# Attention batches without a runtime loop, and half of a batch's head transposes moved between its first score heads

**Profiler page.** How to read it: one execution, slowest core, us unless ns; L and a number is a source line. 1 busy time by engine, 2 the same in 40 slices (tenths; PEclk the granted TensorE clock), 3 DMA queues, 4 the chain that set the end, 5 groups by cost and what they waited for, 6 DMA issues and landing times.

```text
span 972.6 us, 20067 instructions
## 1 busy us (share of the span) xinstructions
PE 844.5 (87%) x6688; PEld 754.4 (78%) x6688; DVE 656.2 (67%) x2335; ACT 502.9 (52%) x1091; POOL 285.3 (29%) x282
## 2 busy tenths in 40 slices
PE   5879999999989999998998999976178999998980
PEld 3868988977887887796897787764168999998980
DVE  4877668677667857857866766753237777787654
ACT  3435365365356456355546535633036767676651
POOL 5520400330230231041042033010314565655541
PEclk9878999999999999999999999977578999999995
DMA  9000000000000000000000000030146677789846
GB/s 274 1 1 1 13 2 24 13 2 13 22 1 6 18 11 2 23 11 2 22 12 1 23 12 0 12 142 12 40 120 186 201 220 214 216 230 338 234 56 183
DMA packets 40159, 70.88 MB, mean 73 GB/s; under 512 B 10946, under 2 KB 35138, under 8 KB 37122
## 3 DMA queue, kind: packets, MB, share of 16 engines
q1 hardware_dynamic: 29074, 57.39, 17.5%
q0 software_dynamic: 9856, 12.13, 6.6%
q10 hardware_dynamic: 1152, 0.49, 0.3%
HBM read 55.25 MB, written 14.81 MB: 72 GB/s over the span
## 4 chain that ended last, share of the span: by engine, by line
PE 53%; issue 14%; DMA 14%; DVE 13%; POOL 3%; ACT 2%; DVEq 0%; SPq 0%; POOLq 0%; another core or an unknown queue 0%; ACTq 0%
PE ps L575 41%; DMA expert_rows<-yo,slot_of 11%; PE ps L668 6%; PE ps L705 3%; DVE ps L1400 2%; DVE ps L1403 2%; POOL expert_rows L552 1%; DVE negm L1403 1%; PE ps L601 1%; DVE negm L1400 1%; POOL xg L541 1%; DMA w_ukv_raw<-in_w_ukv 1%; PE ps L610 1%; DMA xg<-x_normalised,slot_of 1%; PE ps L805 1%
## 5 line engine op out<-in xcount | busy, mean ns | idle before, releaser
L1094 ACT ACTIVATE ex<-ps 128x384 f32<-128x384 f32 x256 | 125.9, 497 | 135.9 <-PE ps L575 124.6
L575 PE MATMUL ps<-qt,kt 128*128 128x256 f32 (+1 forms) x768 | 164.7, 325 | 8.9 <-issue 6.5
L505 POOL TENSOR_TENSOR tok<-tok,swp 128x256 f32<-128x256 f32 x128 | 97.3, 760 | 218.7 <-DVE swp L1355 217.7
L1400 DVE CUSTOM_DVE_ANT_0 ps<-ps,mask 128x128 f32<-128x128 f32 x256 | 76.4, 298 | 76.2 <-PE ps L575 42.8
L575 PEld LDWEIGHTS ps<-qt,kt 128*128 128x128 f32 x768 | 109.2, 193 | 17.6 <-issue 11.2
L1403 DVE CUSTOM_DVE_ANT_0 ps<-ps,mask 128x256 f32<-128x256 f32 x256 | 119.2, 466 | 0.1
L1234 DVE TENSOR_TENSOR wel<-raw,weh 128x768 fp32r<-128x768 f32 x92 | 88.2, 958 | 36.8 <-ACT weh L962 36.2
L552 POOL DMA_INDIRECT expert_rows<-yo,slot_of x46 | 77.7, 1689 | 109.2 <-DMA expert_rows<-yo,slot_of 56.2
L575 PE MATMUL ps<-wh,xth 128*128 128x320 f32 (+2 forms) x352 | 95.8, 354 | 5.2 <-DVE wl L1234 2.8
L1351 DVE TENSOR_TENSOR tok<-ps,cos_t 128x320 f32<-128x320 f32 x128 | 62.8, 491 | 53.1 <-PE ps L575 46.5
L962 ACT ACTIVATE qt<-ps 128x512 f32<-128x512 f32 (+1 forms) x96 | 57.1, 595 | 61.8 <-PE ps L668 60.5
(11 more groups left out here) (164 smaller groups left out, 1979.2 us busy)
## 6 DMA issues: line engine op xcount, KB each, us to landing
raw<-in_w_experts SPq DMA_DIRECT2D x23, 1536.0 KB
mla_branch<-s_b SPq DMA_DIRECT2D x8, 256.0 KB, 2.1
expert_rows<-xn SPq DMA_DIRECT2D x8, 256.0 KB, 2.2
x_normalised<-otk SPq DMA_DIRECT2D x8, 256.0 KB, 2.1
xr<-in_x SPq DMA_DIRECT2D x1, 2048.0 KB
s_tok<-mla_branch SPq DMA_DIRECT2D x1, 2048.0 KB
w_cols_raw<-in_w_cols SPq DMA_DIRECT2D x1, 1792.0 KB, 15.9
x<-expert_rows SPq DMA_DIRECT2D x3, 512.0 KB, 5.1
```

The lines of the kernel that those rows point to most:

```text
L505: nc.gpsimd.tensor_tensor(t, t, swp[:, n % 2, :, :], ALU.add).then_inc(tokd, 1)
L575: return nc.tensor.matmul(o, a, m, start=start, stop=stop, skip_group_check=True, **k)
L1094: nc.scalar.activation(ex[:, h % (2 * G), :], ps[4 + h % 2][:, P:4 * P], ACT.Exp, scale=scale).then_inc(ex_, 1)
L1400: nc.vector.tensor_tensor_reduce(out=o[:, 0:P], in0=o[:, 0:P], in1=mask2[:, 1, :], scale=-1.0, scalar=-2.0 * BIG, op0=ALU.add, op1=ALU.min ...
```

**Starting point.**

| what | value |
|---|---|
| time, median of 3 | 972.46 us |
| profiled execution's own time, and its span | 974.47 us, 972.6 us |
| PE matmul busy | 844.5 us (87%) |
| DVE busy | 656.2 us (67%) |
| ACT busy | 502.9 us (52%) |
| PE share of the chain that ended last | 53% |
| DVE share of that chain | 13% |

**Computes.**

```python
x = L0_attn_x                                   # (8, 256, 256)
xn = _layernorm(x)
# latent attention, 16 heads, per head 16 plain + 64 rotary columns
c_q, c_kv = xn @ w_dq.T, xn @ w_dkv.T
q = concat([c_q @ w_uq.T, rope(c_q @ w_qr.T)]); k = concat([c_kv @ w_uk.T, rope(xn @ w_kr.T)])
s = softmax(causal(q k^T / sqrt(80))) @ (c_kv @ w_uv.T) @ w_out.T
# multi-head attention, 16 heads of 16 columns, then a top-2-of-8 mixture of experts
h = softmax(causal((r @ Wq.T)(r @ Wk.T)^T / 4)) @ (r @ Wv.T)     # r = rmsnorm(xn, w_ln1)
x2 = xn + h @ Wo.T
y = x2 + moe(rmsnorm(x2, w_ln2))                # 8 experts, top 2, silu(gate) * up, down
out = x + s * silu(y)
```

**Change tried.** The five `Fori` loops over batches 1 to 6 become Python loops, so all their instructions are written out with constant waits; the `nop` instructions that stood after some of DVE's and GpSimd's waits go. In P2 only groups 0 to 3 of the transposes stay; groups 4 and 5 follow head 0's scores in T1, and 6 and 7 follow head 1's, with ACT's copies after its exponentials 0 and 1. In T1 the raw multi-head scores go two heads behind the latent scores in place of one. The previous batch's `back` moves from after head 0 to after head 2, `project` from after head 3 to after head 4, and DVE's `normalise` comes ahead of its third odd-head copy in place of behind it.

```diff
-            with pe.Fori(1, last) as b:
+            for b in range(1, last):
                 batch(b, False, True)
...
+            def heads_across(b, u):
+                if u == 1:
+                    wait(pe, mte1, b + 1)
+                if u % 2 == 0 and u < 4:
+                    wait(pe, s2d, 4 * b + u + 2)
+                if u >= 3:
+                    wait(pe, t2e, 8 * b + u - 2)
+                    if (u - 3) % 2 == 0:
+                        wait(pe, t2o, 4 * b + (u - 3) // 2 + 1)
+                a = (qs, ks)[u % 2][:, u // 4, :, :].rearrange("p h c -> p (h c)").bitcast(F32)
+                for j in range(4):
+                    p0 = (4 * (u // 2 % 2) + j) * P
+                    i = nc.tensor.transpose(bank2(u)[:, j * P:(j + 1) * P], a[:, p0:p0 + P], idf[:, :])
+                i.then_inc(tr2, 1)
             def stage_p2(b, after):
                 max_t(b, negm1, mx1, mtr1)
-                for u in range(8):
...
+                for u in range(4):
+                    heads_across(b, u)
                     after.get(u, lambda: None)()
...
                     scores_t(h, ps[4 + h % 2]).then_inc(st, 1)
-                    if h > 0:
-                        max_head(h - 1)
+                    if h >= lag:
+                        max_head(h - lag)
                     if h >= G and h % G == G - 1:
                         values(h // G - 1)
                     after.get(h, lambda: None)()
-                max_head(H - 1)
+                for h in range(H - lag, H):
+                    max_head(h)
...
-                    after1 = {0: back, 3: project, 11: lambda: route_transpose(b - 1),
+                    after1 = {2: back, 4: project, 11: lambda: route_transpose(b - 1),
                               14: lambda: route_logits(b - 1)}
+                after1[0] = lambda: (heads_across(b, 4), heads_across(b, 5))
+                after1[1] = lambda: (heads_across(b, 6), heads_across(b, 7))
...
             def batch(b, first, more):              # ACT
-                stage_p2(b, {})
-                after = {1: lambda: keep_v2(b)}
+                stage_p2(b)
+                after = {3: lambda: keep_v2(b), 0: lambda: (heads_kept(b, 4), heads_kept(b, 5)),
+                         1: lambda: (heads_kept(b, 6), heads_kept(b, 7))}
                 if not first:
-                    after[0] = lambda: keep_back(b - 1, fb2, of2, o2)
+                    after[2] = lambda: keep_back(b - 1, fb2, of2, o2)
...
             def maxima(b, h, col, negm, md, mx):    # DVE
                 wait(dve, md, 16 * b + h + 1)
                 o = ps[2 + h % 2]
-                dve.nop(nofuse=True)
...
                 odd_heads(b, 1)
+                normalise()
                 odd_heads(b, 2)
-                normalise()
                 odd_heads(b, 3)
```

More of the change, by code:

```diff
@@ L410, in _ @@
             store_s(0)
-            with sp.Fori(1, last) as b:
+            for b in range(1, last):
                 row1(b)
@@ L516, in scatter_slots @@
                 pool.wait_ge(posd, r + 1)
-                pool.nop(nofuse=True)
                 for t in range(2):
@@ L524, in _ @@
             pool.wait_ge(s_slot, 16)
-            with pool.Fori(1, last) as b:
+            for b in range(1, last):
                 power2(b - 1)
@@ L735, in max2, with heads @@
                 return head
-            def heads(b, scores_t, st, ex_, exm, pv, ov_, v, before_h0, before_pv0, max_head, after):
+            def heads(b, scores_t, st, ex_, exm, pv, ov_, v, before_h0, before_pv0, max_head, lag, after):
                 before_h0()
@@ L783, in before_h0 @@
                     wait(pe, v1d, 2 * b + 2)
-                return heads(b, scores1, st1, ex1, exm1, pv1, ov1, v1, before_h0, lambda: wait(pe, x2d, b), max2(b), after)
+                return heads(b, scores1, st1, ex1, exm1, pv1, ov1, v1, before_h0, lambda: wait(pe, x2d, b), max2(b), 2, after)
             def stage_t2(b, max_head, after):
@@ L791, in stage_t2 @@
                 heads(b, scores2, st2, ex2, ex2, pv2, ov2, v2, before_h0, lambda: wait(pe, sd, b + 1), max_head,
-                      after)()
+                      1, after)()
             def next_mha(b):
@@ L1061, in keep_v2, with heads_kept, stage_p2 @@
                 i.then_inc(v2d, 1)
-            def stage_p2(b, after):
+            def heads_kept(b, u):
+                wait(act, tr2, 8 * b + u + 1)
+                t = slice(u // 4 * P, (u // 4 + 1) * P)
+                a = bank2(u)[:, :].rearrange("p (h t) -> p h t", h=4)
+                if u % 2 == 0:
+                    h0 = 8 * (u // 2 % 2)
+                    copy(qt2[0:ST, h0:h0 + 8:2, t], a[0:ST, :, :]).then_inc(t2e, 1)
+                else:
+                    copy(kt2[:, 4 * (u // 2 % 2):4 * (u // 2 % 2) + 4, t], a).then_inc(t2e, 1)
+            def stage_p2(b):
                 max_t1(b)
                 wait(act, st2, 16 * b)
[L1066 to L1076, removed]
+                for u in range(4):
+                    heads_kept(b, u)
             def exps(b, st, ex_, pv, ov_, pv_before, fa_before, scale, after):
@@ L1162, in _ @@
             batch(0, True, True)
-            with act.Fori(1, last) as b:
+            for b in range(1, last):
                 batch(b, False, True)
@@ L1595, in _ @@
             batch(0, True, True)
-            with dve.Fori(1, last) as b:
+            for b in range(1, last):
                 batch(b, False, True)
```

**Effect.** The edit cost 0.92% of the run time.

| | before | after |
|---|---|---|
| time, median of 10 runs | 972.96 us | 982.69 us (980.56 to 984.73) |
| ratio, 95% interval | | 1.0092 (1.0077 to 1.0108), 9 us slower |
| one loop batch, first instruction to first instruction | 78.40 us | 79.53 us |
| PE busy, whole span | 844.5 us | 844.3 us |
| DVE busy, whole span | 656.2 us | 656.6 us |

The forecast was 965.5 us. The work on the two busiest engines is unchanged to 0.4 us, so the loss is all waiting. It lies in attention: PE's transpose after the last multi-head maximum of batch 7 starts at 642.33 us before and at 651.68 us after, 9.35 us later.

The account below looks back on a forecast made before the run. PE was taken to bound P2 and T1, with DVE the second limit of T1. The forecast was 972.5 - 5 (T1 with P2) - 2 (written-out loops) = 965.5 us, 80% range 957 to 972.

Parts of the forecast that it names:

- What bounds the kernel: P2 and T1: PE is the bound, busy 4.95 of 5.30 and 23.46 of 24.40 us; DVE second in T1, 20.65 us.
- T1 with P2 shorter by 0.7 us a batch: P2 and T1: half of the idle and waiting time at stake is won, 5 us over seven batches.
- the 1.7 us at stake: P2 and T1, per batch: PE's idle 0.35 + 0.94 us plus the second projection's 0.39 us wait for `ohb`.
- scores in stock: T1, after the first maximum: raw scores two heads behind are ready ahead of DVE, so its small holes shrink.
- The first maximum 0.5 us later: Start of T1: moved transposes need ACT's last copy, four copies now between exponentials, delaying DVE's first maximum about 0.5 us.
- The side that I named for a slower kernel: T1: late maxima never recovered, two maxima behind the last scores, 0.5 us a batch, about 976 us; slower had chance 0.12.
- DVE closer to back to back: T1: after the late first maximum DVE runs with smaller holes; its largest before was 1.50 us, at the previous batch's projection.
- Written-out loops and nops worth 0.3 us a batch: Loop batches, from T2's 3.1 us idle: less register work and no backward jump, mostly hidden; 2 us in all.
- The idle time of P2: P2: PE idles 0.35 us per batch, counted among what the change could win.

**Why the prediction was wrong.**

**The main cause.** The change made the kernel 9 us slower (982.69 us against 972.96, ratio 1.0092) because T1's raw multi-head scores go two heads behind the latent ones. With everything else of the change kept and the raw scores one head behind again from head 2 on, the kernel took 966.33 us, ratio 0.9956: 13 us better than the change and 4 us better than the kernel before. Put alone into the kernel before, two heads behind made it 31 us slower (1003.45 us, ratio 1.0319), 14 us of that by batches 2.05 us longer and most of the rest by falls of the granted clock. The raw heads are the beat by which PE and DVE keep step, since raw head h waits for maximum h - 2. PE's other work stands at latent heads (first values at 7, the next batch's transposes at 10, the routing's at 11), DVE's side work that feeds it at maxima (residual after 4, copy of the batch after 7, scaling after 9). Two heads behind, PE comes to each of these places one raw head earlier, and the maximum that DVE does ahead of the side work need not be done yet. PE then stalls 0.63, 0.75 and 0.52 us in each full batch. And as PE runs its instructions in order, the raw scores that DVE needs next stand behind the stall: DVE's waits for raw scores in P2 and T1 grew from 3.3 to 4.8 us. The Trainium skill, "PSUM — Partial Sum Buffer", section "Engine vs sequencer instructions", says that matmuls start and complete in program order and that VectorE's queue is strict first in, first out. The trace agrees: after PE's 0.52 us wait for the routing's scaled rows, the transposes of these rows start at 325.34 us, the next raw scores follow them, and DVE waits 1.30 us.

That most of it is the order and not the lag's depth itself is shown by moving DVE's side work one head earlier, to match, with the raw scores still two heads behind: the kernel took 972.65 us (ratio 1.0001), P2 with T1 fell from 30.75 to 29.37 us, and the three stalls vanished. The second part is the tail: two maxima stand behind the last scores, so the routing's `ohb` is late and the second projection waits 0.77 us in place of 0.39. (With one head behind and the loops and nops out this wait is gone altogether; with the nops kept it is 0.39.) With the side work earlier and raw head 14 also put ahead of the last values, that wait was 0.56 us and the kernel took 969.48 us (ratio 0.9965), some 3.5 us better again.

**What bounds the kernel: right.** I had PE as the bound of P2 and T1 and DVE as the second limit that closes T1. PE's work in P2 and T1 is the same in both kernels (28.41 and 28.51 us busy), and only its idle time moved, from 1.29 to 2.24 us.

**T1 with P2 shorter by 0.7 us a batch: wrong, this is the step that failed.** (Half of the 1.7 us at stake is also 0.85 and not 0.7, which would have made the forecast 1 us lower.) From the batch's start to the projection that waits for `ohb` it is 31.91 us where it was 30.51 us, 1.40 us longer. I argued that with scores in stock DVE would run back to back. But each raw head waits for the maximum two before it, so the stock is at most two heads at either lag. What I missed beyond that stands in the kernel's code: the places where PE needs DVE's side work are counted in latent heads, DVE does that work counted in maxima, and the lag between the two is what changed.

**The first maximum 0.5 us later: right in size, but hidden, and not the main loss.** It starts 7.60 us after the batch's start. With only the loops written out and the nops out it starts at 7.03 us, so the rest of the change makes it 0.57 us later. Against the kernel before, 7.68 us, nothing shows, since the written-out code had brought it forward by 0.65 us. With raw scores one head behind again it still starts at 7.60 us, and the kernel is 13 us faster, so this delay is at most part of the other 4 us. The side that I named for a slower kernel had this late start and the two maxima behind the last scores, 0.5 us a batch in all; 1.40 us were measured. The two maxima were the smaller part of the loss: moving raw head 14 back was worth some 3.5 us against 9 us for the side work.

**DVE closer to back to back: wrong.** Its largest hole in T1, behind the previous batch's projection, was 1.50 us and is 1.55 us. The projection moved from head 3 to head 4 along with the lag, so it still stands between the same two raw heads.

**Written-out loops and nops worth 0.3 us a batch: right in direction, four times too small.** With these alone the kernel took 963.02 us, ratio 0.9913, and a batch 77.12 us in place of 78.40. I had put the backward jump under other engines' work, because PE starts a batch on DVE's last maximum. But DVE itself stands at the jump: its first copy of a batch started 2.28 us after the first transposes and starts 0.92 us after them in written-out loops with the nops kept, and PE waits for that copy 0.35 to 0.47 us in the loop and not at all in the written-out loops. Where the rest of the 0.9 us comes from is not shown; the waits on register values went together with the jump. Two instruction packets stand at that place in the loop kernel and none in the written-out one. The Trainium skill, "Runtime: NRT & Kernel Launch", section "Instruction fetch mechanics", says that a taken branch to a target outside the current window of two pages forces a DMA fetch of the target page before execution continues. The trace agrees, by the first of those packets, which falls between DVE's last maximum and its late copy; which engine it is for is not shown. Of the 1.28 us a batch, 0.9 us is the loops' and 0.4 us the nops', by batches in which the granted clock stays at 1.00. So this term was about 8 us and not 2. The rest of the change but the lag took back 4 of them, and the 13 us of raw scores two heads behind made the sum a loss of 9.

**The idle time of P2.** I counted its 0.35 us among what the change could win, half of it in the sum, with the transposes moved out of P2. It was PE's wait for DVE's first copy, and the written-out loops took it out with the transposes in their old place (5.30 of 5.30 us busy, from 4.95). So nothing was left for the moved transposes there: the kernel with the transposes' new place and raw scores one head behind takes 0.4 us a batch more than the one with written-out loops and no nops alone (77.51 and 77.12 us). Which part of that is the transposes' and which is `back`'s, `project`'s or the two raw heads that follow latent head 2 together was not tried.

**What stays open.** Written-out loops with the nops kept took 975.25 us (ratio 1.0010) though its undisturbed batch is 0.9 us shorter than before, while loops and nops out together gained 8 to 9 us. So by whole times the gain came only with the nops out. In its profiled execution the falls of the granted clock add 4.4 + 2.3 = 6.7 us and explain most of it; that the other nine executions, 970.57 to 979.73 us, had such falls too is likely from their spread and not shown.

**What to carry to other kernels.**

When two in-order engines keep step by counting heads and each has side work hung on a head number, moving one count moves all the waits between them: list every hook that the other engine waits for, and shift the producer's with it. A deeper lag also leaves more work behind the last item, so look at what closes the stage. And before a change of order is bundled with loops written out, price them apart: here one was worth 8 us and hid a good part of the other's 13.

**What the runs showed of the hardware that I had not expected.**

- The granted clock can fall within a well-filled kernel. In T2, where PE waits for DVE, it read, with the loops written out and the nops kept, 0.62 in a stretch of 4 us behind one with PE busy 2.85 of 4.00 us, and in another kernel 0.57 after one with 3.37 of 5.50 us; there, from 378.4 us on, a pair of matmuls that takes 0.41 us takes 0.63. The clock's two levels are 1.2 and 2.4 GHz, so such a stretch is mostly at the lower one. In the kernel before with raw scores two heads behind this more than doubled the loss, 31 us in place of the 14 us that an undisturbed batch shows. The profiled executions of the kernels before and after show no such fall in batches 1 to 6, though their T2 idles as much (17.92 busy of 21.00 us before). Nor does the idle time alone decide within one kernel: with the loops written out and the nops kept, another batch had PE busy for the same 2.85 of 4.00 us and kept 1.00.
- In the runtime loop DVE's first copy of a batch came 1.4 us later than in written-out code (2.28 against 0.92 us), with two instruction packets at that place; ACT's first copy was not late (0.86 us after the first transposes in the loop, 0.92 us written out with the nops out).
- Six nops in the source, one of them run at each of a batch's 32 maxima and the others once or twice in its routing, are worth 0.4 us a batch (77.49 against 77.12 us).
